# k's copy moved to VectorE, a later entry for one group of expert tiles, and scatters in three parts, in a fused attention and mixture-of-experts kernel

## The chip, the core and the metric

The kernel runs on one core of a Trainium2 chip. The core has five engines with a queue of instructions each: TensorE (matrix products), VectorE, ScalarE, GpSimd and SyncE (it issues most of the DMAs here). They run side by side and wait for one another by semaphores; within a queue the order is that of the program. The metric is the device time of one execution in microseconds (us), the median of several runs.

## What is computed

A block of a transformer over x of 8 batches x 512 tokens x 128 features, in float32:

```
mod = silu(c) @ wmod                      # six vectors per batch: shifts, scales, gates
h = layernorm(x) * (1 + ca) + sa
x = x + ga * attn(h)                      # retention attention, 16 heads, key 8, value 16
h = layernorm(x) * (1 + cb) + sb
x = x + gb * ffn(h)                       # mixture of 8 experts, top 2 for each token
# attn: q, k, v, g projections; q, k rotated; qk * decay mask / denom; @ v;
#       normalised per head; silu(g) * out; @ o_w + o_b
# ffn:  logits = h @ gate_w.T; top-2 weights; for each expert e:
#       y_e = (silu(h @ w1_e.T) * (h @ w3_e.T)) @ w2_e.T, summed with the weights
```

## The kernel before

**Attention.** One pass per batch i of 0 to 7 (`attention_and_tiles(i, b)`, with b = i - 1, whose second half is finished in the pass). A pass normalises and transposes x, projects q and k with their rotated twins, adds them up into `qT` and `kT`, transposes `kT` into rows (`transpose_k`), makes the gates' product (`gate_products`) and four products for values and gates (`values_and_gates`, vg0 to vg3), and then goes through four blocks of 128 tokens: scores by groups of heads, a mask product on VectorE, values, and an update of the running state, which needs k's rows (`state_update`). After each block comes a normalisation per head, for which GpSimd takes a power (`gate_tile`), and the output projection.

**Shared banks.** Most products of a pass land in turn in three PSUM banks. The list `PASS` gives the order; a product may start when the reader of the product three places ahead of it in the list is done. `kT` and `vg1` are three apart: so the second value product waits until k's rows have been copied out. `reader_of` says which engine reads a product out; the readers' two semaphores are counted by it. Before the change ScalarE copies k (`copy_k`, line 912), after parting q into heads (`part_heads`, line 898) and ahead of the second normalisation of batch b (`norm2_apply`, line 919).

**Closing a batch.** After the last block of batch b: two residual sums and the statistics on VectorE (`norm2_stats`), a power on GpSimd (`power`, lines 1576 and 1578), the normalisation on ScalarE, transposes on TensorE (`tail_transposes`, line 629), logits (line 637), back-transposes to rows (`transpose_back`, line 646), the top-2 picks on VectorE (`pick`), and at the end of a group a rank product (line 657) and the routing (`route`), which gives every token its two places and every tile its expert.

**Groups and tiles.** The batches form the groups (0), (1, 2), (3, 4), (5, 6), (7). When a group is routed, GpSimd scatters its tokens' rows to memory, sorted by expert (`scatter`, one DMA for 128 rows, 8 for each batch); SyncE loads them back in chunks of up to 5 tiles of 128 rows (`load_tiles`); and each tile goes through four short steps: transpose (line 677), first products with w1 and w3 (line 688), activation and product on ScalarE and VectorE (lines 988 and 1353), second products with w2 (line 700). There are 99 tiles: 15, 23, 23, 23 and 15; the groups begin with tiles 0, 15, 38, 61 and 84. Results are stored by chunks (`store_results`), gathered back for each batch by GpSimd (`gather`, 8 DMAs), combined by VectorE (`combine`) and sent out (`store`). Half of the last batch's results are summed on TensorE instead (`sum_half`, `sum_whole`) and the other half gathered in four DMAs at the end.

**The order.** It is written out by hand. `ENTRY` gives each tile the step at which it enters; `STEPS_IN` puts 57 steps between the parts of the passes, the others come after the last pass in `last_tail`, with the closing of batch 7 between them: `GATED_AT`, `TAIL_AT`, `LOGITS_AT`, `RANK_AT` count steps from `TAIL_STEP` = 57. `COMBINED_AT` gives the tail step after which VectorE combines a batch. SyncE's list of loads and stores is fixed; `load_weights(n)` in it asks for the weights of the tiles before n, each after the first products six tiles earlier, and what stands behind it in the list waits.

The few lines that set the tail on GpSimd's queue, before the change:

```python
attention(7, 6, after_gates=((gather, 1, 0, 8),), after_tile0=((scatter, 3, 0, 8),), after_tile2=((scatter, 3, 8, 12),))
gate_tile(B - 1, T - 1)
scatter(3, 12, 16)
power(B - 1, norm[1], ln2_step, rstd2_step, rstd2_ready)
```

Of the kernel before, what the change touches and what calls it, by code (L numbers as in the profile page):

```python
# [99 lines left out]

def reader_of(name):

    return "act" if name.rstrip("0123456789") in ("raw", "gatedT", "hT", "vg", "kT", "rows") else "dve"


PLACES = 18
# [16 lines left out]
    return range(first, first + STEPS_IN[i][place])  # L123


ENTRY = [k + (3 if k >= FIRST_TILE[1] else 0) for k in range(NT)]
LAG, WEIGHTS, ACTS = 3, 6, 3
STEPS = ENTRY[-1] + 4
OWN = FIRST_TILE[-1]
STORED = NT - 2  # L130
COMBINED_AT = {2: 14, 3: 20, 4: 32, 5: 41}
TILE_OF = {entry: k for k, entry in enumerate(ENTRY)}
TAIL_STEP = sum(sum(row) for row in STEPS_IN)

# [1 line left out]
def program(nc, x, tables, small, vgb, ob, w13, w2, rows, results, out):  # L136
    with ExitStack() as ctx:
# [130 lines left out]
        def filled_at(i, name):  # L268

            return FILL[i, name] + 1  # L270
# [18 lines left out]
            return rows_back[g % 2], 16 * TOP * T * (g // 2 + 1)  # L289

        LN_STEPS = 5
        GATED_AT, TAIL_AT, LOGITS_AT, RANK_AT = 5, 8, 8, 11

        LAST = len(GROUPS) - 1

# [582 lines left out]
        def _(act):  # L878
# [124 lines left out]
            def attention_and_tiles(i, b):  # L1003
                tile_steps(i, 0)
                if b is not None:
                    copy_raw(b, T - 1)
                norm_T(i, "hT", hT, 0, 1)
                tile_steps(i, 1)
                if b is not None:
                    copy_gated(b, T - 2)  # L1010
                tile_steps(i, 2)
                tile_steps(i, 3)
                if b is not None:
                    copy_gated(b, T - 1)
                tile_steps(i, 4)
                tile_steps(i, 5)
                if b is None:
                    take_values(i, 0)
                    take_values(i, 1)
                part_heads(i)  # L1020
                copy_k(i)
                if b is not None:
                    norm2_apply(b)
                    take_values(i, 0)
                tile_steps(i, 6)
                if b is not None:
                    tail_norm_T(b)
                    take_values(i, 1)
                take_values(i, 2)
                take_values(i, 3)  # L1030
                tile_steps(i, 7)
                tile_steps(i, 8)
                copy_out(i, 0)
                tile_steps(i, 9)
                if b is not None and GROUPS[GROUP_OF[b]][-1] == b:
                    exps(GROUP_OF[b])
                copy_raw(i, 0)
                if b is not None:
                    copy_rows(b)
                tile_steps(i, 10)  # L1040
                tile_steps(i, 11)
                copy_out(i, 1)
                tile_steps(i, 12)
                tile_steps(i, 13)
                copy_raw(i, 1)
                tile_steps(i, 14)
                copy_gated(i, 0)
                copy_out(i, 2)
                tile_steps(i, 15)
                copy_raw(i, 2)  # L1050
                copy_gated(i, 1)
                tile_steps(i, 16)
                if i < B - 1:
                    norm1_apply(i + 1)
                copy_out(i, 3)
                tile_steps(i, 17)
# [32 lines left out]
        def _(dve):  # L1089
# [50 lines left out]
            def add_rotated(i, n):  # L1140

                if i > 0:
                    dve.wait_ge(out_full, i * T)
                to, a, b, last = ((qT, q_cos, q_sin, "qrot"), (kT, k_cos, k_sin, "krot"))[n]
                dve.wait_ge(reader(last), read_at(i, last))
                dve.tensor_tensor(to[:], a[:], b[:], ALU.add).then_inc(qk_ready, 1)

            def take_gates(i):

# [264 lines left out]
            def attention_and_tiles(i, b):  # L1414
# [18 lines left out]
                if b is not None:  # L1433
                    residual(b, T - 1)
                    norm2_stats(b)
                tile_steps(i, 5)
                take_gates(i)
                if i == 0:
                    prepare_modulation(1)
                    dve.wait_ge(masks_loaded, 16)  # L1440
                    rows_of = h2_rows[:].rearrange("p r n t d -> p (r n) t d")[:, :, :, D + 1]
                    dve.tensor_copy(rows_of, table("token_here").unsqueeze(1).to_broadcast([P, ROWS_RING * TOP, T]))\
                       .then_inc(token_set, 1)
# [111 lines left out]
        def _(pool):  # L1555
# [79 lines left out]
                    pool.wait_ge(*stored(c))  # L1635
                pool.sem_inc(gather_go, 1)

            def attention(i, b, after_gates=(), after_tile0=(), after_tile2=()):

                if b is not None:  # L1640
                    gate_tile(b, T - 1)
# [6 lines left out]
                for move, *which in after_tile0:  # L1648
                    move(*which)
                gate_tile(i, 1)  # L1650
                if i < B - 1:
                    power(i + 1, norm[0], ln1_step, rstd1_step, rstd1_ready)
                gate_tile(i, 2)
# [14 lines left out]
            attention(4, 3, after_gates=((scatter, 1, 6, 16),), after_tile0=((gather, 0, 0, 8),))  # L1668
            attention(5, 4, after_tile0=((scatter, 2, 0, 6),))
            attention(6, 5, after_gates=((scatter, 2, 6, 16),))  # L1670
            attention(7, 6, after_gates=((gather, 1, 0, 8),), after_tile0=((scatter, 3, 0, 8),), after_tile2=((scatter, 3, 8, 12),))
            gate_tile(B - 1, T - 1)
            scatter(3, 12, 16)
            power(B - 1, norm[1], ln2_step, rstd2_step, rstd2_ready)
            for g in (2, 3):
                gather(g, 0, TOP * T)
            scatter(LAST, 0, TOP * T)
            for g in range(4, B - 1):
                gather(g, 0, TOP * T)
            gather_ready(B - 1)  # L1680
            for t in range(2):
                for way in range(TOP):
# [88 lines left out]
```

## Time and profile before

| | us |
|---|---|
| median of 3 runs (lowest to highest) | 542.61 (541.17 to 544.5) |
| the profiled execution | 542.25 |
| its span, first to last instruction | 540.5 |
| TensorE busy | 486.7 (90%) |
| VectorE busy | 326.6 (60%) |
| GpSimd busy | 279.0 (52%) |
| ScalarE busy | 232.1 (43%) |

The span is one profiled execution; the 1.75 us around it belong to the time but to no instruction. A busy share is an average over stages with different limits. Times of rows count from the start of the span.

### The profile page before, as it was taken

How to read it: one execution, taken by the hardware profiler on the slowest of the kernel's cores; microseconds unless marked ns; L12 is line 12 of the kernel's file. 1: busy time of each engine (PE TensorE's matmuls, PEld its weight loads, DVE VectorE, ACT ScalarE, POOL GpSimd, SP SyncE). 2: the span in 40 equal slices, each digit the busy share in tenths (PEclk: the TensorE clock that was granted, in tenths of full speed). 3: DMA queues.
4: the chain of work that ended last, by engine and by line, in shares of the span. 5: the costliest groups of instructions: out<-in, count | busy, mean ns of one | idle time of the engine just before them, and what ended most of it. 6: DMA issues, size and time to landing. Idle time of an engine off the chain costs nothing.

```text
span 540.5 us, 12173 instructions
## 1 busy us (share of the span) xinstructions
PE 486.7 (90%) x3859; PEld 360.9 (67%) x3859; DVE 326.6 (60%) x1077; ACT 232.1 (43%) x632; POOL 279.0 (52%) x252
## 2 busy tenths in 40 slices
PE   4999899889998999899989998999899976998973
PEld 2467565655785677566856786678567776898973
DVE  4655777457745875657658845755677631743543
ACT  2313521462356324522573367437543453555530
POOL 2126416832352266588522854725456885574562
PEclk9999999999999999999999999999999997999988
DMA  6260034313122141132331432533324175799942
GB/s 211 90 226 1 2 144 147 85 55 139 40 84 80 59 129 44 36 83 76 99 103 59 141 98 67 148 112 102 96 66 120 51 225 145 231 318 289 281 111 58
DMA packets 55788, 62.83 MB, mean 116 GB/s; under 512 B 4976, under 2 KB 38896, under 8 KB 55600
## 3 DMA queue, kind: packets, MB, share of 16 engines
q1 hardware_dynamic: 51760, 53.86, 32.4%
q0 software_dynamic: 3968, 8.20, 5.1%
q8 instruction: 34, 0.56, 0.4%
q14 instruction: 26, 0.21, 0.1%
HBM read 42.61 MB, written 19.43 MB: 115 GB/s over the span
## 4 chain that ended last, share of the span: by engine, by line
PE 64%; POOL 11%; issue 7%; DVE 6%; DMA 6%; ACT 5%; SPq 0%; POOLq 0%; DVEq 0%; ACTq 0%
PE bank L561 12%; PE bank L688 10%; PE bank L520 6%; PE bank L591 5%; PE bank L700 5%; POOL rows L1601 5%; PE bank L736 4%; PE bank L585 4%; PE bank L544 3%; POOL y_back L1623 3%; PE bank L606 3%; PE bank L622 2%; ACT q_heads L898 2%; POOL head_rstd L1585 2%; PE bank L599 2%
## 5 line engine op out<-in xcount | busy, mean ns | idle before, releaser
L1585 POOL TENSOR_TENSOR head_rstd<-head_var,minus_half 128x16 f32<-128x16 f32 x32 | 96.4, 3011 | 116.4 <-DVE head_var L1184 116.0
L688 PE MATMUL bank<-xT,w_sb 128*128 128x128 f32 x792 | 107.3, 279 | 4.3 <-DVE act_sb L1353 3.2
L1173 DVE TENSOR_TENSOR probs<-bank,tab 128x512 f32<-128x512 f32 x128 | 82.4, 685 | 39.4 <-PE bank L591 21.1
L688 PEld LDWEIGHTS bank<-xT,w_sb 128*128 128x128 f32 x792 | 99.7, 197 | 7.6 <-issue 5.5
L1353 DVE TENSOR_TENSOR act_sb<-silu_h,bank 128x256 f32<-128x256 f32 x99 | 41.2, 417 | 72.8 <-PE bank L700 42.4
L561 PE MATMUL bank<-q_heads,kT 32*128 32x512 f32 x256 | 83.8, 638 | 0.8 <-ACT k_rows L912 0.3
L1623 POOL DMA_INDIRECT y_back<-results,dest x60 | 57.7, 962 | 39.3 <-DMA results<-y_rows 21.7
L1601 POOL DMA_INDIRECT rows<-h_rows,dest x64 | 63.4, 990 | 27.2 <-issue 19.6
L988 ACT ACTIVATE silu_h<-bank 128x256 f32<-128x256 f32 x99 | 38.1, 385 | 59.3 <-PE bank L688 59.3
L700 PE MATMUL bank<-w_sb,act_sb 128*128 x396 | 62.0, 280 | 0.8 <-issue 0.8
L736 PEld LDWEIGHTS bank<-tab 128*128 128x128 f32 x268 | 35.8, 192 | 28.9 <-issue 21.7
L700 PEld LDWEIGHTS bank<-w_sb,act_sb 128*128 128x128 f32 x396 | 53.0, 195 | 1.6 <-issue 1.6
L982 ACT COPY xT<-bank 128x128 f32<-128x128 f32 x99 | 26.3, 266 | 61.7 <-PE bank L677 61.7
L736 PE MATMUL bank<-tab 128*128 128x128 f32 x268 | 45.4, 293 | 0.0
L996 ACT ACTIVATE y_rows<-bank,tile_rows 128x128 f32<-128x128 f32 x99 | 36.4, 368 | 10.6 <-PE bank L700 4.9
L544 PE MATMUL bank<-sml,hT 128*128 128x512 f32 x64 | 33.4, 603 | 7.6 <-ACT k_rows L912 7.6
L1576 POOL TENSOR_TENSOR norm_rstd<-norm_rstd,minus_half 128x4 f32<-128x4 f32 x16 | 16.5, 1029 | 45.7 <-DVE norm_rstd L1109 45.7
L946 ACT COPY outT<-bank 128x512 f32<-128x512 f32 x32 | 18.8, 586 | 47.3 <-PE bank L591 47.3
L561 PEld LDWEIGHTS bank<-q_heads,kT 32*128 32x128 f32 x256 | 24.9, 183 | 17.8 <-issue 9.7
L677 PE MATMUL bank<-tab,tile_rows 128*128 128x128 f32 x99 | 28.7, 289 | 8.5 <-DMA tile_rows<-rows 8.5
L591 PE MATMUL bank<-probs,v_sb 128*32 128x128 f32 x1024 | 34.6, 276 | 1.1 <-DVE probs L1173 1.1
L950 ACT COPY gatedT<-bank 128x256 f32<-128x256 f32 x32 | 11.9, 372 | 51.3 <-PE bank L614 51.3
(163 smaller groups left out, 772.9 us busy)
## 6 DMA issues: line engine op xcount, KB each, us to landing
w_sb<-in_w SPq DMA_DIRECT2D x99, 256.0 KB, 3.1
tile_rows<-rows SPq DMA_DIRECT2D x15, 325.0 KB, 4.5
rows<-y_back SPq DMA_DIRECT2D x3, 1495.0 KB, 6.4
results<-y_rows SPq DMA_DIRECT2D x14, 320.0 KB, 3.7
x_sb<-in_x SPq DMA_DIRECT2D x8, 256.0 KB
rows<-y_back SPq DMA_DIRECT2D x2, 975.0 KB, 6.0
out<-x SPq DMA_DIRECT2D x7, 256.0 KB
tile_rows<-rows SPq DMA_DIRECT2D x6, 260.0 KB, 3.7
```

The costliest lines, as they stand in the source:

```text
L544: pe.matmul(ps[:], hT[:, t * P:(t + 1) * P], weight("vgw"), start=True, stop=False)
L561: filled(pe.matmul(ps[:].rearrange("p (h m) -> p h m", h=HG), kT[rows, t * P:(t + 1) * P], q_heads[rows, :, t * P:(t + 1) * P], start=True ...
L591: last = pe.matmul(ps[j * HP:(j + 1) * HP, :], v_sb[:, t, h, :], probs[:, h, :], start=(t == 0), stop=True, skip_group_check=True)
L688: last = pe.matmul(h_bank[k % 2][:, n * P:(n + 1) * P], w13_sb[:, k % WEIGHTS, n * P:(n + 1) * P], xT[:, k % 2, :], start=True, stop=True)
L700: last = pe.matmul(y_bank[:, 0:D], act_sb[:, k % ACTS, n * P:(n + 1) * P], w2_sb[:, bass.ds(tile_experts[k % 4], 1), n, :].rearrange("p o ...
L736: pe.matmul(h_bank[k % 2][:, 0:P], ident, ident, start=True, stop=True)
L988: act.activation(silu_h[:, k % 2, :], h_bank[k % 2][:, 0:I], ACT.Silu).then_inc(silu_ready, 1)
L1173: dve.tensor_tensor(probs[:, g * HG:(g + 1) * HG, :], bank(i, f"score{t}{g}")[:].rearrange("p (h m) -> p h m", h=HG), causal.unsqueeze(1). ...
L1353: dve.tensor_tensor(act_sb[:, k % ACTS, :], silu_h[:, k % 2, :], h_bank[k % 2][:, I:2 * I], ALU.mult).then_inc(act_ready, 1)
L1585: pool.tensor_tensor(head_rstd[:], head_var[:, t % 2], minus_half[:], ALU.pow).then_inc(pool_norm_step, 1)
L1601: pool.indirect_dma_start(out=rows[n], out_offset=bass.IndirectOffsetOnAxis(ap=dest[:, way, b * T + t:b * T + t + 1], axis=0), in_=h2_rows ...
L1623: pool.indirect_dma_start(out=y_back[:, g % 2, way, t, :], out_offset=None, in_=results[GROUP_OF[g]], in_offset=bass.IndirectOffsetOnAxis( ...
```

## The change

Three edits. VectorE instead of ScalarE copies k's transposed rows, ahead of the gates (in the first pass behind them). The tiles of group 3 (batches 5 and 6) and after it enter three steps later; in the three empty steps stand the closing products of batch 7, whose logits and rank move by one step; the combinations of batches 2 to 5 move by 3, 3, 3 and 6 steps. Group 3's 16 scatters are issued as 6, 3, 3 and 4 instead of 8, 4 and 4. The loop of gathers at the end is written out.

```diff
-    return "act" if name.rstrip("0123456789") in ("raw", "gatedT", "hT", "vg", "kT", "rows") else "dve"
+    return "act" if name.rstrip("0123456789") in ("raw", "gatedT", "hT", "vg", "rows") else "dve"
...
-ENTRY = [k + (3 if k >= FIRST_TILE[1] else 0) for k in range(NT)]
+ENTRY = [k + (3 if k >= FIRST_TILE[1] else 0) + (3 if k >= FIRST_TILE[3] else 0) for k in range(NT)]
...
-COMBINED_AT = {2: 14, 3: 20, 4: 32, 5: 41}
+COMBINED_AT = {2: 17, 3: 23, 4: 35, 5: 47}
...
-        GATED_AT, TAIL_AT, LOGITS_AT, RANK_AT = 5, 8, 8, 11
+        GATED_AT, TAIL_AT, LOGITS_AT, RANK_AT = 5, 8, 9, 12
...
                 part_heads(i)
-                copy_k(i)
...
+            def copy_k(i):
+                dve.wait_ge(turn_full, filled_at(i, "kT"))
+                dve.tensor_copy(k_rows[:], bank(i, "kT")[:].rearrange("p (t m) -> p t m", t=T)).then_inc(read, 1)
...
                 tile_steps(i, 5)
+                if i:
+                    copy_k(i)
                 take_gates(i)
                 if i == 0:
+                    copy_k(i)
...
-            attention(7, 6, after_gates=((gather, 1, 0, 8),), after_tile0=((scatter, 3, 0, 8),), after_tile2=((scatter, 3, 8, 12),))
+            attention(7, 6, after_gates=((gather, 1, 0, 8),), after_tile0=((scatter, 3, 0, 6),), after_tile1=((scatter, 3, 6, 9),), after_tile2=((scatter, 3, 9, 12),))
             gate_tile(B - 1, T - 1)
             scatter(3, 12, 16)
...
-            for g in (2, 3):
-                gather(g, 0, TOP * T)
-            scatter(LAST, 0, TOP * T)
-            for g in range(4, B - 1):
-                gather(g, 0, TOP * T)
+            gather(2, 0, 8)
+            gather(3, 0, 8)
+            scatter(4, 0, 8)
+            gather(4, 0, 8)
+            gather(5, 0, 8)
+            gather(6, 0, 8)
```

## Rows read from the trace of the kernel before

**Rows 1.** TensorE's waits, whole span: released by what, total us, times, longest.

```profile
PE bank L677 <- DMA tile_rows<-rows: 8.5, 2, 6.6
PE bank L544 <- ACT k_rows L912: 7.6, 5, 1.5
...
PE bank L561 <- ACT k_rows L912: 0.3, 1, 0.3
```

**Rows 2.** Timeline of TensorE, batch 7's pass: start, us, operation [idle before, releaser].

```profile
389.70 1.10 PE L544 MATMUL bank<-sml,hT 128*128 128x512 f32 x2 [1.51 <-ACT k_rows L912]
...
391.93 0.60 PE L629 MATMUL bank<-tab,n_sb 128*128 128x128 f32 x4
```

**Rows 3.** Timeline of ScalarE in the same stretch.

```profile
388.99 0.57 ACT L912 COPY k_rows<-bank 128x512 f32<-128x512 f32 x1
389.46 1.65 ACT L919 ACTIVATE n_sb<-x,norm_shift,norm_rstd 128x128 f32<-128x128 f32 x4
```

**Rows 4.** Timeline of TensorE over the tail.

```profile
449.87 0.48 PE L677 MATMUL bank<-tab,tile_rows 128*128 128x128 f32 x1 [6.61 <-DMA tile_rows<-rows]
...
454.63 1.06 PE L637 MATMUL bank<-sml,h2T 128*128 128x8 f32 x8 [0.87 <-ACT h2T L957]
...
457.58 1.06 PE L688 MATMUL bank<-xT,w_sb 128*128 128x128 f32 x8
...
493.41 0.33 PE L677 MATMUL bank<-tab,tile_rows 128*128 128x128 f32 x1 [1.90 <-DMA tile_rows<-rows]
...
518.93 1.66 PE L688 MATMUL bank<-xT,w_sb 128*128 128x128 f32 x8 [3.00 <-DVE act_sb L1353]
...
522.86 0.61 PE L700 MATMUL bank<-w_sb,act_sb 128*128 x4
```

**Rows 5.** Timeline of GpSimd from group 3's first scatter to the last gather.

```profile
411.73 1.07 POOL L1601 DMA_INDIRECT rows<-h_rows,dest  x1 [2.82 <-DVE dest L1345]
...
442.38 0.97 POOL L1601 DMA_INDIRECT rows<-h_rows,dest  x1 [0.30 <-issue]
...
444.49 0.20 POOL L1578 TENSOR_TENSOR norm_shift<-norm_minus_mean,norm_rstd 128x4 f32<-128x4 f32 x1
...
464.19 0.96 POOL L1623 DMA_INDIRECT y_back<-results,dest  x1 [9.04 <-DMA results<-y_rows]
...
527.29 0.95 POOL L1623 DMA_INDIRECT y_back<-results,dest  x1 [3.04 <-DMA results<-y_rows]
```

**Rows 6.** The chain of waits that ended last, over the tail: start, us, what.

```profile
459.76 3.55 DMA results<-y_rows
...
489.04 4.33 DMA tile_rows<-rows
```

**Rows 7.** Timeline of VectorE, batch 7's pass.

```profile
387.30 0.42 DVE L1155 COPY gates<-bank 128x256 f32<-128x256 f32 x1
```

**Rows 8.** Groups of instructions by line and form: count, busy us, mean ns, idle before.

```profile
L1173 DVE TENSOR_TENSOR probs<-bank,tab 128x512 f32<-128x512 f32 x128 | 82.4, 685 | 39.4 <-PE bank L591 21.1 <-PE bank L561 17.3
```

**Rows 9.** Timeline of GpSimd, batch 4's pass.

```profile
222.68 0.72 POOL L1565 TENSOR_TENSOR ow_gated<-sml,gates 128x256 f32<-128x256 f32 x1 [0.55 <-DVE gate_ffn L1164]
```

**Rows 10.** Timeline of TensorE, batch 4's pass.

```profile
255.23 0.44 PE L614 MATMUL bank<-tab,gated 128*128 128x128 f32 x2 [1.06 <-POOL gated L1591]
```

**Rows 11.** All instructions of line 1576: ns shortest/median/longest, first and last start.

```profile
L1576 POOL TENSOR_TENSOR norm_rstd<-norm_rstd,minus_half x16: 1007/1008/1277, 5.6 to 443.4; 128x4 f32<-128x4 f32 x16
```

**Rows 12.** Timeline of VectorE over the tail.

```profile
457.54 0.18 DVE L1234 COPY r_lg<-bank 128x32 f32<-128x32 f32 x1
...
461.02 0.21 DVE L1277 TENSOR_REDUCE picked<-picks 128x8 f32<-128x32 f32 x1
...
516.31 0.69 DVE L1489 TENSOR_TENSOR y_sum<-y_back 128x512 f32<-128x512 f32 x1 [2.69 <-DMA y_back<-results,dest]
```

**Rows 13.** Table of windows, busy by engine, granted TensorE clock, DMA share, GB/s.

```profile
449.80:455.50 5.70, 4.76 (x25) 4.36 (x26) 0.42 (x1) 1.80 (x4) 4.13 (x5) 0.59 0.55 164
455.50:493.40 37.90, 34.45 (x296) 33.22 (x295) 18.87 (x74) 21.23 (x69) 22.51 (x23) 1.00 0.84 252
```

More of the change, by code:

```diff
@@ L1636, in gather_ready, with attention @@
                 pool.sem_inc(gather_go, 1)
-            def attention(i, b, after_gates=(), after_tile0=(), after_tile2=()):
+            def attention(i, b, after_gates=(), after_tile0=(), after_tile1=(), after_tile2=()):
                 if b is not None:
@@ L1650, in attention @@
                 gate_tile(i, 1)
+                for move, *which in after_tile1:
+                    move(*which)
                 if i < B - 1:
```

## The prediction

> **What bounds the kernel now.** The list of waits of TensorE comes first, because the page has it busy in 90% of the span: what it waits for is what can be gained. At its head stand the tiles' rows, 8.5 us in two places, and the copy of k's transposed rows, 7.6 us in five places of 1.5 us [rows 1]. Then the timelines of these places, engine by engine, to see who ends last. In an attention pass (batch 7 here) the second value product starts at 389.70 after 1.51 us of idle, released by ScalarE's copy of k, 388.99 to 389.56 [rows 2, 3]. In the tail the two waits are group 3's first tile (tile 61, at 449.87, 6.61 us) and group 4's (tile 84, at 493.41, 1.90 us) [rows 4]. Last the chain of waits over the tail: it runs less along TensorE than along GpSimd and the DMAs: scatter of group 3, load, tile 61, store of group 2's last results, gather of batch 3, scatter of group 4, load, tile 84, store, gathers of batches 5 and 6, a 3.00 us wait of TensorE for VectorE, last store, last gather [rows 4 to 6]. So the tail is worth what shortens that chain, not what TensorE saves.
>
> The profiled execution took 542.25 us, 540.5 of span and 1.75 around it; the median of the three runs is 542.61, so a sum made against 542.25 reads 0.4 more for the median.
>
> **Part 1, k's copy on VectorE.** Removed from ScalarE: eight copies of 0.57 us [rows 3]. Added to VectorE: eight of 512 elements out of PSUM. VectorE makes no such copy in the trace; the nearest row, its mask product over the same 128x512 from PSUM, takes 0.685 us [rows 8], the other end is ScalarE's 0.57; I take 0.69. In pass 7 VectorE turns to the gates at 387.30 [rows 7]; k's copy will stand there and end at 388.0, and the value product, which could have run at 389.70 - 1.51 = 388.2, waits for nothing. Of the 1.5 us not all stays. ScalarE's normalisation of the batch before starts at 389.0 in the copy's place, takes its 1.65 us and ends at 390.6 [rows 3]; the transposes of it, at 391.93 now, would have their turn at 390.4 [rows 2] and so run at 390.7. Late next is that normalisation, and 1.2 us are gained. Five passes wait so [rows 1]: 6.0 us. The first pass waits 0.3 us on the same copy for its scores [rows 1]; VectorE comes to it sooner there; 0.3 us.
>
> What queues behind the copy on VectorE are the gates, 0.6 to 0.7 us later in every pass, and behind them GpSimd's gating of the output weights. In batch 4's pass GpSimd waits for the gates (0.55 us before 222.68 [rows 9]) and then works through ten scatters and eight gathers without a rest, at whose end TensorE waits 1.06 us for it [rows 10]. So that pass loses 0.6 us. In batch 1's pass nothing is queued on GpSimd in that way, and the value products end ahead of the normalisation either way: nothing. In batch 6's pass group 2's second scatter comes 0.6 us later while TensorE comes 1.2 earlier; whether its tiles then wait I can't read to a tenth, and take 0.2 lost, between 0 and 0.6. Sum of part 1: 6.0 + 0.3 - 0.6 - 0.2 = 5.5 us, with ends 3.5 (a fifth less from each pass, and the losses whole) and 6.6. The routing of group 3 (411.73 on GpSimd [rows 5]) moves with TensorE, so this reaches tile 61.
>
> GpSimd raises the variance to its power just where VectorE would copy k. The sixteen rows of that operation have a shortest of 1.007 us, a median of 1.008 and a longest of 1.277 [rows 11], though the gates' copy, which reads PSUM as well, starts beside it in the passes [rows 7]: no copy from PSUM holds GpSimd up here. The Trainium skill (SBUF — State Buffer, Who interferes with whom) says that a VectorE copy in a two-port mode takes the port pair shared with GpSimd for the whole instruction and blocks it, which would speak against this part; the Trainium skill (VectorE: DVE Perf Modes, Mode 2×_2P) also says that this mode needs an operand in SBUF, which agrees with the rows. By the second the sum stays, by the first alone it is the lock rival's.
>
> **Part 2, scatters in thirds.** The same 16 issues and the same gates; two fewer issues stand ahead of the second tile's gate. TensorE's wait there goes, but it then only reaches its wait for tile 61 sooner. On GpSimd's queue the 16 issues and three gates run from 411.73 to the end of the last one, 443.35 [rows 5], with some 0.7 us of small waits in them: 0.3 us taken (0 to 0.8) for the rows of tile 61 and the power behind them.
>
> **Part 3, the gap of three steps.** Tile 61 is what was waited for, so its later step costs nothing: steps 64 to 66 hold only the ends of tiles 59 and 60, and batch 7's closing products now stand between them. The shift is ready at 444.69 [rows 5], four normalisations end at 446.5 (1.65 us [rows 3]), the transposes at 447.1 (0.60 [rows 2]), the scaling at 448.0 (0.87) and the logits at 449.0 (1.06 [rows 4]). The picks run from 457.54 to 461.23 with a tile's product of 0.42 us among them [rows 12], so 3.3 us: ready at 452.3. Tile 61 enters at 450.0, as before; ScalarE first writes two row copies (two of the size of k's, until 451.2), and tile 61's first products end at 452.6. The rank product follows, then tile 62's first products, from 453.1 to 454.1 against 457.58 to 458.64 now [rows 4]: 4.5 us at the full clock. What has gone from in front of them are the transposes, the logits with their 0.87 us wait, and two second products. But in this stretch the granted clock was 0.59, between the two levels (1.2 and 2.4 GHz), after the 6.6 us of idle [rows 13]. The gap is now partly filled and partly idle; were it all at the lower level, some 2 us would go. I take 3.5, between 2 and 4.5.
>
> Tile 62 matters because SyncE issues the weights of tiles 66 to 68, each after the first products six tiles back, ahead of the store of group 2's last results; that store (459.76, 3.55 us [rows 6]) releases batch 3's gather at 464.19, for which GpSimd stands idle 9.04 us, and scatter 4 follows in its queue [rows 5]. So scatter 4, its load and tile 84 all come 3.5 us earlier. Group 4's route ends near 457, before that scatter's turn. TensorE needs less than before for tiles 62 to 83 (the back-transposes and the rank are gone from there), so it waits 2 to 4 us at tile 84; that costs nothing more unless the clock falls, which is in the lower end.
>
> **Part 4, batch 5's combination three tiles later.** The other COMBINED_AT steps move as far as their tiles. Now VectorE waits 2.69 us for batch 5's rows, and its three operations of 0.7 us end at 518.45 [rows 12], ahead of two tiles' products; TensorE waits 3.00 us before 518.93 and runs slowly until 522.86, where tile 96's second product begins that releases the last store [rows 4]. With tile 97's product ahead of the combination, tile 97 starts at 515.93 and tile 96's second product comes some 4.6 us earlier. Late next are two. The combination itself starts behind tile 97's product (515.93 + 0.9 + 0.8 for the activation and the product + 0.6 for its map = 518.2) and ends at 520.4; batch 5's output, and behind it the last store, wait for it on SyncE's queue. And GpSimd is free only at 527.29 - 3.04 = 524.25 [rows 5]. So the last gather starts near 525. I take 2.2 us, between 0.5 and 3. The rewritten list of gathers is the same list.
>
> **Sum.** 5.5 + 0.3 + 3.5 + 2.2 = 11.5 us: 542.25 - 11.5 = 530.75, for the median 531. All low ends give 6.0 us, all high ends 14.9: 536.6 to 527.7.
>
> **Rivals.** *Saturated transfers.* The DMA engines are busy 84% from 455 to 493 [rows 13], and tile 84's load took 4.33 us [rows 6]. If the same bytes in 3.5 us less only land later, part 3 and half of part 4 go: 11.5 - 4.6 = 6.9 us, 535.7. For it: that share; against it: the weights are asked for at the pace of tiles, which hardly rises. 0.14.
> *k no earlier.* If VectorE comes to the copy later than ScalarE did, part 1 gives nothing and the gates' delay remains: 11.5 - 6.3 = 5.2, 537.4. In pass 7 VectorE has 1.5 us in hand. 0.07.
> *Lock.* The copy holds GpSimd up for its 0.69 us in the power; the normalisation, late next already, then keeps 0.5 of 1.2 us in five passes, and batches 1 and 4 lose 0.7 each: 11.5 - 3.5 - 1.4 = 6.6, 536.0. [Rows 11] speak against it. 0.04.
> *Slow tiles (slower than before).* Place: tiles 61 to 84. TensorE, at the lower clock after idling and stopped again by the rank's wait and VectorE's routing, doesn't get back to the higher level. Tile 97's first products took 1.66 at the lower clock, tile 62's 1.06 [rows 4]; with the second products and the transpose a step is some 1.0 us longer. From 12 steps on the whole gain is lost; over all 22 it is 542.25 + 22 - 11.5, near 553. Against it: the last time the clock was back after 5.7 us [rows 13]. 0.04.
>
> **Chances.** Forecast 0.68, saturated 0.14, k no earlier 0.07, lock 0.04, slow 0.04, and 0.03 for anything else. The range 527.5 to 537.5 holds the forecast's ends and the three smaller gains. A measurement here tells 1% (5.4 us) from nothing: below 537.2 lie the forecast but for its edge, the saturated case, the lock and half of the late k, so faster 0.84, same 0.11, slower 0.05.
>
> **What would show it.** The second value product without idle before it in batches 2, 3, 5, 6 and 7, the transposes of the normalisation waiting 0.2 to 0.3 us; in batch 4's pass a GpSimd wait near 1.6 us; closing products ahead of tile 61; batch 3's gather starting 18 us after the last scatter of group 3 is issued instead of 22; a wait of 2 to 4 us at tile 84; no wait for VectorE near the end. Wrong would make it: k's copy ending later than ScalarE's did, tile 62's first products no sooner than 7 us after tile 61, or a last gather that still starts 34 us after tile 84.

## The result, and the profile after

| | before | after |
|---|---|---|
| median of 10 executions each, side by side (lowest to highest), us | 542.54 (540.9 to 544.5) | 538.02 (532.69 to 540.9) |
| ratio after to before, 95% interval | | 0.9901 (0.9873 to 0.9929) |
| the profiled execution, us | 542.25 | 539.28 |
| its span, us | 540.5 | 537.5 |
| mean granted clock over its span | 0.987 | 0.971 |
| TensorE busy, us (share) | 486.7 (90%) | 493.2 (92%) |

The change gains 4.5 us, 1.0%, where 11.5 were forecast. Ratios and their intervals, here and below, leave out executions that took over 1.5% longer than the fastest of their kernel, so they differ a little from the ratios of the medians. The last two lines of the table are the first hint: the instructions of TensorE are the same 3859, it is busy 6.5 us longer with them, and the clock is lower.

The list of TensorE's waits of the kernel after (released by what: total us, times, longest) answers to [rows 1]:

```profile
PE bank L544 <- DVE k_rows L1149: 1.6, 3, 0.6
...
PE bank L677 <- DMA tile_rows<-rows: 0.2, 1, 0.2
```

Of the 7.6 us for k 1.6 are left, of the 8.5 us for tiles' rows 0.2. The pass of batch 7 (timeline of all engines: start, us, operation [idle before, releaser]) answers to [rows 2, 3, 7]:

```profile
388.13 1.01 POOL L1582 TENSOR_TENSOR norm_rstd<-norm_rstd,minus_half 128x4 f32<-128x4 f32 x1 [6.30 <-DVE norm_rstd L1108]
388.31 0.68 DVE L1149 COPY k_rows<-bank 128x512 f32<-128x512 f32 x1
388.91 0.41 DVE L1158 COPY gates<-bank 128x256 f32<-128x256 f32 x1
389.14 1.10 PE L544 MATMUL bank<-sml,hT 128*128 128x512 f32 x2
390.00 1.63 ACT L919 ACTIVATE n_sb<-x,norm_shift,norm_rstd 128x128 f32<-128x128 f32 x4
391.69 0.66 PE L629 MATMUL bank<-tab,n_sb 128*128 128x128 f32 x4 [0.16 <-ACT n_sb L919]
```

The copy stands where it was forecast and takes 0.68 us (0.69 was taken), the value product behind it waits for nothing, and the transposes wait 0.16 us for the normalisation, which is late next. In each of the five passes the logits now come 6.4 us after k's transposes instead of 7.4 (in batch 7's 387.08 to 393.47, before 386.08 to 393.45). So scatter 3 should start some 5.5 us sooner. It doesn't. The timeline of GpSimd after, which answers to [rows 5]:

```profile
411.54 1.07 POOL L1607 DMA_INDIRECT rows<-h_rows,dest  x1 [2.82 <-DVE dest L1348]
...
441.96 0.97 POOL L1607 DMA_INDIRECT rows<-h_rows,dest  x1 [0.30 <-issue]
...
462.78 0.94 POOL L1629 DMA_INDIRECT y_back<-results,dest  x1 [8.06 <-DMA results<-y_rows]
...
523.86 1.21 POOL L1629 DMA_INDIRECT y_back<-results,dest  x1 [2.15 <-DMA results<-y_rows]
```

Against before these starts are 0.2, 0.4, 1.4 and 3.4 us earlier; 5.5, 5.8, 9.3 and 11.5 were forecast. Where the first 5.3 us went, the windows show. First the kernel before, three stretches of its passes (us; busy us of TensorE, its weight loads, VectorE, ScalarE, GpSimd; granted clock; DMA share; GB/s), then the same of the kernel after, with the tail behind them, which answers to [rows 13]:

```profile
58.00:107.00 49.00, 44.85 (x344) 29.02 (x344) 32.66 (x122) 17.41 (x42) 26.20 (x24) 1.00 0.32 104
160.00:214.00 54.00, 51.09 (x409) 36.12 (x408) 36.75 (x130) 24.55 (x64) 24.92 (x22) 1.00 0.26 82
214.00:266.00 52.00, 49.02 (x382) 33.14 (x382) 34.78 (x108) 21.39 (x55) 38.15 (x35) 1.00 0.25 72
...
446.00:460.00 14.00, 9.26 (x64) 8.73 (x64) 2.88 (x17) 5.20 (x15) 7.01 (x8) 0.76 0.50 143
```

```profile
58.00:107.00 49.00, 44.92 (x341) 29.56 (x340) 32.91 (x121) 16.85 (x41) 24.70 (x23) 0.97 0.32 104
160.00:214.00 54.00, 52.44 (x408) 37.37 (x407) 37.12 (x131) 24.26 (x63) 24.55 (x22) 0.97 0.25 83
214.00:266.00 52.00, 48.18 (x364) 32.57 (x363) 34.25 (x107) 18.95 (x49) 36.24 (x34) 0.97 0.21 62
...
446.00:460.00 14.00, 12.34 (x68) 11.51 (x68) 7.75 (x50) 5.67 (x18) 6.61 (x7) 0.63 0.53 155
460.00:490.00 30.00, 27.17 (x235) 26.29 (x234) 11.37 (x24) 16.28 (x54) 20.83 (x22) 1.00 0.95 287
```

Before, the passes ran wholly at the higher level (2.4 GHz). After, each of the three stretches holds one piece, at 100, 185 and 257 us, in which the clock was at the lower level (1.2 GHz). TensorE's rows of the kernel after in the passes of batches 1, 3 and 4 and in the tail, which answer to [rows 4, 10]:

```profile
98.93 0.44 PE L614 MATMUL bank<-tab,gated 128*128 128x128 f32 x2 [1.18 <-POOL gated L1597]
...
100.40 1.92 PE L585 MATMUL bank<-qT,state 128*128 128x128 f32 x8
...
187.19 1.92 PE L688 MATMUL bank<-xT,w_sb 128*128 128x128 f32 x8
...
257.01 0.44 PE L614 MATMUL bank<-tab,gated 128*128 128x128 f32 x2 [1.78 <-POOL gated L1597]
257.39 1.92 PE L688 MATMUL bank<-xT,w_sb 128*128 128x128 f32 x8
...
446.07 0.66 PE L629 MATMUL bank<-tab,n_sb 128*128 128x128 f32 x4 [2.19 <-ACT n_sb L919]
...
450.35 0.42 PE L677 MATMUL bank<-tab,tile_rows 128*128 128x128 f32 x1
452.20 0.48 PE L677 MATMUL bank<-tab,tile_rows 128*128 128x128 f32 x1 [1.43 <-ACT xT L982]
452.47 1.91 PE L688 MATMUL bank<-xT,w_sb 128*128 128x128 f32 x8
455.14 1.92 PE L688 MATMUL bank<-xT,w_sb 128*128 128x128 f32 x8
...
491.16 0.33 PE L677 MATMUL bank<-tab,tile_rows 128*128 128x128 f32 x1 [0.20 <-DMA tile_rows<-rows]
```

Eight products of a tile take 1.06 us at the higher level [rows 4] and 1.91 to 1.92 here. In the tail the order is the new one: the closing products ahead of tile 61, no wait for its rows, tile 62's first products (455.14) 4.8 us after tile 61's transpose instead of 7.7. But between 446 and 460 us the clock was 0.63, lower than in the profile of before although the 6.6 us of idle are gone. It fell at some 448.5 us: the logits at 447.60 still took the 1.06 us of [rows 4]. So the 2.19 us wait lies ahead of the fall, and the one of 1.43 us came when the clock was already low. Tile 84 waits 0.20 us for its rows instead of the 2 to 4 forecast: TensorE comes to it late itself.

So two questions went to the chip. Is each part worth what it was priced at when the clock holds? And is it the idling left in the gap that takes the clock away?

### The profile page after: what moved, and what is told of

It reads as the page before. It is cut to its first block, busy times and chain, and to the rows that moved or that the text cites. A ratio compares the mean times of both kernels' runs of the same rounds, so it can differ in the third digit from the quotient of the medians.

```text
span 537.5 us, 12173 instructions
## 1 busy us (share of the span) xinstructions
PE 493.2 (92%) x3859; PEld 365.8 (68%) x3859; DVE 331.4 (62%) x1085; ACT 228.3 (42%) x624; POOL 280.2 (52%) x252
## 4 chain that ended last, share of the span: by engine, by line
PE 69%; POOL 9%; DVE 6%; ACT 6%; issue 5%; DMA 3%; POOLq 0%; SPq 0%; DVEq 0%; ACTq 0%
PE bank L561 14%; PE bank L688 11%; PE bank L520 6%; PE bank L591 6%; PE bank L700 5%; PE bank L736 5%; PE bank L585 4%; POOL y_back L1629 3%; POOL rows L1607 3%; PE bank L606 3%; PE bank L622 3%; PE bank L544 3%; ACT n_sb L919 2%; PE bank L599 2%; PE bank L677 2%
## 5 line engine op out<-in xcount | busy, mean ns | idle before, releaser
L688 PE MATMUL bank<-xT,w_sb 128*128 128x128 f32 x792 | 109.2, 283 | 3.2 <-DVE act_sb L1356 3.2
L688 PEld LDWEIGHTS bank<-xT,w_sb 128*128 128x128 f32 x792 | 101.7, 200 | 6.0 <-issue 4.5
L520 PE MATMUL bank<-hT,sml 128*128 128x512 f32 x64 | 32.0, 633 | 1.2 <-ACT hT L886 1.2
```

Of the source, the lines that this page charges most:

```text
L520: filled(pe.matmul(ps[:], weight("wqk")[:, n * D:(n + 1) * D], hT[:], start=True, stop=True))
L688: last = pe.matmul(h_bank[k % 2][:, n * P:(n + 1) * P], w13_sb[:, k % WEIGHTS, n * P:(n + 1) * P], xT[:, k % 2, :], start=True, stop=True)
```

## The experiments

The theory: each part does what the forecast says, and what is missing is time at the lower clock, in the gap in every execution and in the passes in some. The rival: the parts themselves are worth less (the copy or the new order of the tail only moves the waits elsewhere).

**One part at a time.** Three kernels, one part of the change each, in one set with the kernel before beside them.

c1_copy, the copy of k alone:

```diff
-    return "act" if name.rstrip("0123456789") in ("raw", "gatedT", "hT", "vg", "kT", "rows") else "dve"
+    return "act" if name.rstrip("0123456789") in ("raw", "gatedT", "hT", "vg", "rows") else "dve"
```

> The kernel before with k's copy on VectorE alone. Theory (the gain is real and given back by the clock): each of batches 2, 3, 5, 6 and 7 is shorter by 1.0 us between the transposes of k and the logits, 5 us less 0.6 in batch 4's pass, but stretches at the lower clock appear inside the passes in some executions (three of some 3.4 us in the profiled one of the changed kernel, 1.7 us each), none in the kernel before: time 0 to 4 us below it, with more spread between its runs. Rival (the passes gain nothing at any clock, another wait has taken the place): no change, and the passes no shorter where the clock is full. Forecast's view: 5.5 us less.

Measured: 540.02 us (535.03 to 544.92, 12 executions), ratio 0.9926 (0.9884 to 0.9968). Its profiled execution took 535.73 us at clock 0.986, with no low stretch in the passes, and GpSimd's timeline there has scatter 3 6.0 us earlier than [rows 5]:

```profile
405.77 1.07 POOL L1607 DMA_INDIRECT rows<-h_rows,dest  x1 [2.81 <-DVE dest L1348]
```

Of these 6.0 us 0.6 lie in the first 62 us and are not the copy's (see the sum below); the rest is near the 5.5 forecast. Over all executions the copy is worth less, 4.0 us by the ratio (0.74% of 542.3) and 2.3 us by the medians, and the executions' mean clocks run from 0.969 to 0.986, the median 0.98; the kernel before beside it had 0.975 to 0.987, median 0.984.

c2_gap, the later entry with `COMBINED_AT`, `LOGITS_AT` and `RANK_AT`:

```diff
-ENTRY = [k + (3 if k >= FIRST_TILE[1] else 0) for k in range(NT)]
+ENTRY = [k + (3 if k >= FIRST_TILE[1] else 0) + (3 if k >= FIRST_TILE[3] else 0) for k in range(NT)]
...
-COMBINED_AT = {2: 14, 3: 20, 4: 32, 5: 41}
+COMBINED_AT = {2: 17, 3: 23, 4: 35, 5: 47}
```

> The kernel before with the three empty steps, the moved closing products and the later combinations alone. Theory: tile 62's first products 1.5 to 2.5 us earlier because the closing products run at the lower clock, and the end 1 to 1.5 us shorter behind tile 84: 3 us less. Rival (what was lost was lost here: tile 62 gains nothing): 1 us less. Forecast's view: 5.7 us less.

Measured: 538.82 us (536.08 to 541.38, 10), ratio 0.9933 (0.9896 to 0.997): 3.6 us, where parts 3 and 4 were 5.7 in the forecast. In its profile the clock is at the lower level from 446 to 457 us.

c3_thirds, the scatters alone:

```diff
-after_tile0=((scatter, 3, 0, 8),), after_tile2=((scatter, 3, 8, 12),)
+after_tile0=((scatter, 3, 0, 6),), after_tile1=((scatter, 3, 6, 9),), after_tile2=((scatter, 3, 9, 12),)
```

> The kernel before with the scatters in thirds alone. Both views: 0.2 to 0.4 us less, which is within what the runs can tell; the wait of TensorE for the second tile's gate in batch 7's pass gone.

Measured: 543.06 us (539.74 to 545.39, 12), ratio 0.9992 (0.9958 to 1.0026). No difference can be told, as 0.3 us couldn't be. Its profile is a second one with the old order of the tail, and in the windows' view the clock between 446 and 460 us is lower there than in the kernel after:

```profile
446.00:460.00 14.00, 10.74 (x49) 10.34 (x50) 2.22 (x13) 3.97 (x10) 6.29 (x7) 0.53 0.50 138
```

So the 0.76 of the kernel before is that of one execution.

**The gap kept busy.** c4_tail_busy is the kernel after with 16 products of the identity, whose results nobody reads, where TensorE would idle in the gap: nine ahead of the transposes, two ahead of the logits, five ahead of tile 61's first products. They write to a bank that is free there (in the code the three counts are entries of a list).

```diff
+            def spin(times):
+                k = next_h[0]
+                if k >= 2:
+                    pe.wait_ge(act_ready, k - 1)
+                for _ in range(times):
+                    pe.matmul(h_bank[k % 2][:, 0:P], ident, ident, start=True, stop=True)
...
+                spin(9)
                 tail_transposes(b)
...
+                spin(2)
                 logits(b)
...
+                    if s == RANK_AT - 1:
+                        spin(5)
                     tile_step(TAIL_STEP + s)
```

> The changed kernel with 16 idle products of the identity matrix in the gap of the tail (9 ahead of the transposes, 2 ahead of the logits, 5 ahead of tile 61's first products), where TensorE has nothing to do. Theory: the granted clock stays at 2.4 GHz through the gap, tile 62's first products come about 2.5 us earlier and the time is 2 to 3 us below the changed kernel's (538), near 535.5. Rival (the lower clock there is hidden behind VectorE's picks and ScalarE's copies): no change to the changed kernel.

Measured: 529.36 us (528.92 to 531.06, 6), ratio 0.9749 (0.9705 to 0.9793); all clocks 0.990 to 0.994. More work in the same order makes the kernel 8.7 us faster than the change alone was in the first comparison, where 2 to 3 were expected. Of the 9.1 us between the two profiles' spans 6.3 lie ahead of scatter 3 (405.28 against 411.54), before the first added product runs: this execution has no low piece in its passes, and nothing shows that the added products have a part in that. The gap's share is 2.7 us. TensorE's tail in its profile (line numbers are higher by 1 here, by 13 for GpSimd):

```profile
439.80 0.66 PE L630 MATMUL bank<-tab,n_sb 128*128 128x128 f32 x4 [0.17 <-ACT n_sb L932]
...
445.26 1.06 PE L689 MATMUL bank<-xT,w_sb 128*128 128x128 f32 x8
...
446.67 1.06 PE L689 MATMUL bank<-xT,w_sb 128*128 128x128 f32 x8
...
484.17 0.33 PE L678 MATMUL bank<-tab,tile_rows 128*128 128x128 f32 x1 [2.55 <-DMA tile_rows<-rows]
```

And GpSimd's two starts in the same profile:

```profile
405.28 1.07 POOL L1620 DMA_INDIRECT rows<-h_rows,dest  x1 [2.82 <-DVE dest L1361]
...
453.84 0.94 POOL L1642 DMA_INDIRECT y_back<-results,dest  x1 [5.36 <-DMA results<-y_rows]
```

The 2.19 us wait ahead of the transposes is down to 0.17, the tile's products take 1.06 us, and tile 62's first products come 41.4 us after scatter 3 (446.67 - 405.28) instead of before's 45.9 (457.58 - 411.73 [rows 4, 5]). That is 4.5 us, the forecast's figure for the full clock. Batch 3's gather starts 18.2 us after group 3's last scatter (435.69), where 18 were foretold and the kernel after had 20.8: a sign that failed there is met once the clock holds. The wait at tile 84 is 2.55 us, within the 2 to 4 foretold, but that says less: the repeat e1 below waits 3.04 us there with the gap at the lower clock.

**The second set** asked whether the pieces in the passes come back, whether filling the idle there removes them, and what idle products do without the change. It ran on another chip than the first set; the kernel before took 544.03 us there, 542.3 in the first. e1_after_again is the kernel after, without an edit:

> The changed kernel once more, beside the three others on one chip, so that its executions can be set against theirs by granted clock. The runs so far lie on a line: at a mean clock of 0.987 the kernel before takes 540.3 us, and the copy alone at 0.986 takes 535.4. Theory (what the copy gains is spent on stretches at the lower clock, which come and go between executions): runs from 532 to 541 us, the mean clock from 0.985 down to 0.97, the time following the clock. Rival (16 idle products in the tail can't change the passes, so the earlier chip made the difference): runs near 531 to 533 with a clock of 0.985, as steady as with those products.

Measured: 533.92 us (531.88 to 538.3, 6), ratio 0.9826 (0.978 to 0.9872), clocks 0.975 to 0.992. The same program, 4 us faster than in the first comparison (0.9826 to 0.9901 by the ratios). Its profile has one of the three pieces, at 100 us, and scatter 3 starts at 408.35.

e2_pass_busy, the kernel after with idle products in the passes only (`spin` as above):

```diff
+                if i:
+                    spin(3)
                 transpose_out(i, 0)
...
+                if i in (1, 4):
+                    spin(6)
                 transpose_gated(i, 1)
```

> The changed kernel with idle products of the identity matrix in the passes, where its profiled execution lost the clock: 6 ahead of the second gated transposes in the passes of batches 1 and 4, where TensorE waits for GpSimd, and 3 ahead of the first head transposes of batches 1 to 7. They cost up to 0.7 us per pass where nothing is waited for. Theory: the low stretches at 100, 186 and 257 us go, 5 us less in the executions that had them, near 534 with a smaller spread. Rival (the low stretches are drawn by something else than TensorE's idle time): as slow as the changed kernel or 2 us slower.

Measured: 535.75 us (534.72 to 536.79, 6), ratio 0.9858 (0.9817 to 0.9899, against e1's 0.978 to 0.9872): no gain over the kernel after. Its profile has no low piece in the passes, but the low stretch of the gap, from 442 to 454 us. Its idle products cost time of their own: scatter 3 starts at 407.61, 2.0 us later than in f1 below, which lost no piece without them.

e3_before_busy, the kernel before with idle products ahead of tile 61:

```diff
                 for s in range(GATED_AT, TAIL_AT):
+                    if s == TAIL_AT - 1:
+                        spin(28)
                     tile_step(TAIL_STEP + s)
```

> The kernel before with 28 idle products in its own gap, ahead of tile 61. Theory: the low clock behind the gap costs the kernel before some 3 us on the way to tile 62's first products, and this version, with the gap's place and everything else unchanged, is 2 to 3 us faster. Rival (the gap costs by its length alone): no change. If it is faster by 10, the idle products alone do what the changed kernel with them did.

Measured: 541.05 us (539.25 to 542.35, 12), ratio 0.9949 (0.9922 to 0.9977). In its profile the clock is 1.00 from 430 to 460 us, and tile 61 finds its rows there, without a wait:

```profile
449.13 0.27 PE L677 MATMUL bank<-tab,tile_rows 128*128 128x128 f32 x1
```

The kernel before gains 0.5% from idle products in its gap; the kernel after gained 1.5% (0.9749 to 0.9901).

e4_gap_busy is c2_gap with c4's 16 products:

> The three empty steps without k's copy and without the thirds, with the 16 idle products of the earlier run in the gap. Theory: the changed kernel with them (529.4) less the copy's 5 us: near 534.5. Rival (the copy gains nothing, and the idle products all of it): near 530.

Measured: 535.62 us (534.18 to 538.99, 7), ratio 0.9852 (0.9812 to 0.9893), against 0.9933 for c2_gap. Its passes are those of the kernel before, ScalarE copies k, and yet its profiled execution has a piece at the lower clock at 100 us. So the copy isn't needed for such a piece. TensorE's rows there:

```profile
99.31 0.44 PE L615 MATMUL bank<-tab,gated 128*128 128x128 f32 x2 [1.45 <-POOL gated L1604]
...
101.24 1.91 PE L586 MATMUL bank<-qT,state 128*128 128x128 f32 x8
```

**The third set**, on the first set's chip again, repeated the two ends beside each other. f1_after_third is the kernel after again:

> The changed kernel a third time, for its clock. Theory (stretches at the lower clock come and go between executions, in the passes behind waits of TensorE and behind the gap): runs from 531 to 541 us with mean clocks from 0.992 down to 0.97, and some 0.55 us more for each 0.001 of clock; the profile shows the low stretch behind the gap and none to three in the passes. Rival (a fixed cost that the clock only accompanies): times that don't follow the clock.

Measured: 536.39 us (532.75 to 541.81, 9), ratio 0.9871 (0.984 to 0.9902). Its profiled execution, 534.12 us, has none of the three pieces. TensorE's rows at the place where the kernel after had its first:

```profile
98.31 0.44 PE L614 MATMUL bank<-tab,gated 128*128 128x128 f32 x2 [1.18 <-POOL gated L1597]
...
99.78 1.06 PE L585 MATMUL bank<-qT,state 128*128 128x128 f32 x8
...
441.89 1.85 PE L637 MATMUL bank<-sml,h2T 128*128 128x8 f32 x8
```

The same program, the same wait of 1.18 us, and behind it 1.06 us for what took 1.92 in the first profile. In the gap, though, the logits take 1.85 us against 1.06 [rows 4]: there the clock is low in this execution too. GpSimd's rows of the same profile:

```profile
405.64 1.07 POOL L1607 DMA_INDIRECT rows<-h_rows,dest  x1 [2.82 <-DVE dest L1348]
...
457.04 0.94 POOL L1629 DMA_INDIRECT y_back<-results,dest  x1 [8.23 <-DMA results<-y_rows]
```

f2_both_busy, c4's products and five more ahead of the gating's transposes in two passes:

```diff
+                if i in (1, 4):
+                    spin(5)
                 transpose_gated(i, 1)
```

> The changed kernel with the 16 idle products in the gap and 5 more ahead of the second gated transposes in the passes of batches 1 and 4, where TensorE waits 1.2 and 1.8 us for GpSimd anyway. Theory: where the kernel with the gap filled has no low stretch in a pass they change nothing (529), and its slower executions go; so 529 with a smaller spread. Rival (they hold TensorE up): 1 us slower than the kernel with only the gap filled.

Measured: 530.53 us (529.46 to 532.51, 6), ratio 0.9778 (0.9741 to 0.9815).

f3_copy_busy is c1_copy with e3's 28 products:

> k's copy on VectorE alone, with 28 idle products in the gap of the kernel before. Theory (the copy gains 5 us wherever the clock holds): 541.0, the kernel before with those products, less 4.5 to 5.5: near 536. Rival (the copy's gain is an accident of the clock): 540 or more.

Measured: 536.85 us (530.93 to 539.64, 6), ratio 0.9839 (0.9783 to 0.9894): 1.1% below e3_before_busy (0.9839 to 0.9949, across two sets), 6.0 us for the copy. Its clocks run from 0.984 to 0.996; in the profiled execution the clock is low from 447 to 458 us all the same, behind the 28 products. But there they ended before the rows came, and TensorE waited again:

```profile
446.04 0.33 PE L677 MATMUL bank<-tab,tile_rows 128*128 128x128 f32 x1 [1.91 <-DMA tile_rows<-rows]
```

So 28 products in one lump don't fill the old order's gap in every execution; whether one lump is enough where it covers the whole wait isn't settled by the one profile of e3 in which it did.

f4_tail_busy_again is c4 without an edit:

> The changed kernel with the 16 idle products in the gap once more, on the chip of the other three. Theory: 528.9 to 531 again, or up to 533 where a pass loses the clock; against the changed kernel on this chip 4 to 8 us less. Rival (the 529 belonged to that chip): no nearer than 2 us to the changed kernel.

Measured: 530.01 us (529.26 to 533.48, 6), ratio 0.9779 (0.9738 to 0.982). Level with f2, so five products in two passes add nothing to the 16 in the gap. This kernel is the fastest of the first set and level with f2 as the fastest of the third, 2.2 to 2.5% below the kernel before and 0.9 to 1.5% below the kernel after.

**The sum, taken apart.** Three stretches of each profiled execution: to scatter 3's start, from there to batch 3's first gather, from there to the end of the span (us; the first two times from the GpSimd rows, [rows 5] for before). The first five have the old order of the tail, the others the new one.

| profile | scatter 3 | to the gather | to the end | span |
|---|---|---|---|---|
| before | 411.73 | 52.46 | 76.3 | 540.5 |
| c1_copy | 405.77 | 52.03 | 76.1 | 533.9 |
| c3_thirds | 410.95 | 55.33 | 75.8 | 542.1 |
| e3_before_busy | 411.48 | 50.54 | 77.7 | 539.7 |
| f3_copy_busy | 406.34 | 56.85 | 73.6 | 536.8 |
| after | 411.54 | 51.24 | 74.7 | 537.5 |
| e1_after_again | 408.35 | 51.24 | 76.9 | 536.5 |
| f1_after_third | 405.64 | 51.40 | 75.3 | 532.3 |
| e2_pass_busy | 407.61 | 51.66 | 74.8 | 534.1 |
| c2_gap | 410.68 | 51.85 | 74.0 | 536.5 |
| e4_gap_busy | 413.58 | 48.86 | 74.8 | 537.2 |
| c4_tail_busy | 405.28 | 48.56 | 74.6 | 528.4 |
| f2_both_busy | 405.92 | 48.65 | 74.4 | 529.0 |
| f4_tail_busy_again | 406.06 | 48.59 | 73.5 | 528.1 |

The first column is the copy, with one caution: at k's transposes in batch 1's pass the profiles already differ (61.94 us before, 61.20 in c2, in which ScalarE copies k too). From there to scatter 3 the four profiles with ScalarE's copy and no low piece take 349.5 to 349.9 us, the six with VectorE's copy and no low piece (e2 left out for its added products) 344.4 to 345.1: the copy gains 5.0 us by the means. The kernel after takes 349.7 with its three pieces, so they cost 5.0 us; e1 takes 346.4 with one, e4 351.3 with one. A piece costs some 1.7 us.

The second column is the gap. The new order takes 51.2 to 51.9 us in the five profiles without idle products there, with the clock low for 10.2 us of it, and 48.6 to 48.9 in the four with them. The old order takes 52.0 to 56.9 us in four profiles, with the clock low for 6.8 to 13.6 us, and 50.5 in e3, in which it held. So the lower clock costs the new order some 3 us, and with the clock held in both the new order is 1.7 to 2.0 us shorter. The third column is the end of the tail; it runs from 73.5 to 76.9 in the new order and from 73.6 to 77.7 in the old, too widely to read part 4 from it.

## Why the prediction was wrong

It said 531.0 us with a range of 527.5 to 537.5; the first comparison gave 538.02, half a microsecond outside; the repeats gave 533.92 and 536.39, inside it. All three lie above the forecast, so the sum was too large for the kernel as it stands.

**Part 1, 5.5 us.** The mechanism held and the size nearly: 0.68 us on VectorE, the normalisation late next, 1.0 us from each of five passes (1.2 forecast), 5.0 us up to scatter 3. The ends given for this part, 3.5 and 6.6, don't follow from its terms, which add up to some 3.9 and, without any loss, to 6.3. Two signs were off in detail: batch 2's value product still waits 0.38 us, and the other waits for the copy in the list above are new ones of 0.60 us in the passes of batches 1 and 4, which came out in the sum as small losses. GpSimd's wait in batch 4's pass was 1.31 us in f1 and 1.78 in the first profile, around the 1.6 foretold. What failed is what the sum left out: it took the passes' clock to be 1.00, because one profile of before showed it so. In the first profile three low pieces took all of the 5.0 us back.

**Part 2, 0.3 us.** From scatter 3's start to its last issue: 30.42 us against 30.65 before, 0.2.

**Part 3, 3.5 us: the step that failed in every profile of the changed kernel.** It priced the gap at 4.5 us for the full clock, took one off, and said that some 2 would go were it all at the lower level. With the clock held up to tile 62, that tile came 4.5 us sooner and the gather, with part 2, 3.9 (c4). Without, in the first profile, tile 62 came 2.3 us sooner (455.14 - 411.54 = 43.6), so that 2.2 went, near the 2 named where the sum took one; and the gather came 1.1 to 1.2 us sooner in the three profiles, so 2.7 to 2.8 went there. The forecast took the filled gap for less harmful than the 6.6 us of idle; but a wait of 2.19 us remained in it, and behind it the clock was low for 10.2 us, where the profile of before has 6.8. That the new order keeps the clock worse than the old isn't shown, as c3 has 13.6 us with the old. Nor is c4's gain the order's alone: it is counted from a gap of before at the lower clock, and against e3, with the clock held in both, 1.7 to 2.0 of the 3.9 us are left. The Trainium skill (TensorE: Matmul & The Clock Gate, A second HAM failure mode: psum-queue depth-cycling) describes a kernel whose short idles between groups of products made the clock swing between its levels; the tail of the kernel after agrees in part: the clock fell behind a wait of 2.19 us, but once and not to and fro.

**Part 4, 2.2 us.** VectorE's 3.00 us wait [rows 4] is gone and the last gather moves by 3.4 us, of which 2.25 are tile 84's (493.41 to 491.16): 1.2 for this part. In e1 there is none of it: the last gather follows batch 3's first by 63.0 us, before by 63.1. The next in line was the one named, the combination of batch 5 and SyncE's queue behind it. The last operation of the combination ends at 517.67, the store goes at 518.14 and takes 4.84 us. VectorE's start of the combination after, answering to [rows 12], and the chain's line for that store:

```profile
515.50 0.72 DVE L1495 TENSOR_TENSOR y_sum<-y_back 128x512 f32<-128x512 f32 x1
```

```profile
518.14 4.84 DMA results<-y_rows
```

**The rivals.** Saturated transfers: not in f4, where the DMA engines are busy 100% from 460 to 490 us and tile 84 still follows group 4's last scatter by 9.2 us (before 9.7); in c4 it is 11.1, so there some 1.4 us may be this rival's. k no earlier: no. Lock: no; the power beside the copy takes 1.01 us (the row at 388.13), as in [rows 11], which agrees with the second of the two pages that the prediction weighed. Slow tiles: the right mechanism in the wrong place. It looked for the lower clock behind the gap, in tiles 61 to 84; there it was back at 1.00 from 460 us on. It was lost inside the gap and, in some executions, in the passes.

**With the gap kept busy on both sides the sum is nearly the forecast, in part by luck.** c4_tail_busy against e3_before_busy: 0.9749 / 0.9949 = 0.980, about 10.9 us; with f4 0.983, 9.3 us. 11.5 was forecast, but from a kernel before that loses the clock in its gap. And the shares are others: between the profiles of e3 and c4 6.2 us lie ahead of scatter 3, 2.0 in the gap and 3.1 behind it, where 5.5, 3.8 and 2.2 were forecast. Between executions of one mean clock it reads alike: two executions of the kernel after at 0.984 took 532.69 and 532.75 us, five of the kernel before at 0.984 took 542.1 to 542.6.

**What stays open.** Why one execution loses the clock at a place where the next one with the same waits doesn't isn't shown. Nor is it settled whether the copy makes such pieces more frequent: c1's median clock is 0.004 below before's, but of seven profiles with the copy and nothing added in the passes two have low pieces (after three, e1 one), of five without the copy one (e4). Why executions with the 16 products (c4, f4) lose so little in the passes, which lie ahead of the products, isn't shown either. There is only one profile of the kernel before, so where its slower executions lose time wasn't seen; c3, with a gap 2.9 us longer, points to the gap.

## What to carry to other kernels

Price a step of the tail at both levels of the clock, and ask of a gap not only how long its longest wait is but how much idling is left in it when the work is moved in: here removing a 6.6 us wait left a wait of 2.2 us and some 10 us at the lower clock. Where TensorE must wait anyway, idle products can be worth as much as the reordering: 16 of them took 2.7 us out of the gap, and the kernel with them was 0.9 to 1.5% faster. And one profile shows one execution; compare the mean clocks of all of them before a clock of 1.00 goes into a sum.

## What the runs showed of the hardware

The time of an execution follows its mean granted clock: over 57 executions of the kernel before a straight line falls by 0.59 us for each 0.001, from 547.2 and 549.2 us at 0.975 to 539.6 to 542.3 at 0.987; over 25 of the kernel after by 0.44 us. It is no strict rule: one execution of the kernel after took 533.23 us at 0.992, two 532.7 and 532.8 at 0.984.

The lower level can come without a long wait: at 187.19 us of the kernel after TensorE was at the lower level, busy 52.44 of 54 us in the window around it, and since 172 us it had not waited more than 0.56 us at a time. And it comes in some executions and not in others at the same place (1.92 and 1.06 us for L585 behind the same 1.18 us wait). The Trainium skill (TensorE: Matmul & The Clock Gate, What's actually happening) says that the count of slow products at a kernel's start differs from run to run; here the same is seen in the middle of one.

Where idle products leave no long wait in the gap, the clock held: 16 in three places kept it at the higher level up to 452 us (c4) or from 430 to 470 us throughout (e4, f2, f4), 28 in one lump throughout in e3; in f3, where a wait of 1.91 us stood behind the lump, it was low from 447 to 458 us.
